# Attention scores as products of 32 rows at four row positions of TensorE, with the step's orders laid out anew

**Profiler page.** The page is one execution under the profiler, slowest core; times in us unless marked ns, Lnnn a source line. Parts: engine busy times, 40 slices in busy tenths (PEclk is TensorE's granted clock), DMA queues, the critical chain, the costliest instruction groups (busy, mean ns, idle before and its releaser), DMA issues.

```text
span 566.6 us, 13236 instructions
## 1 busy us (share of the span) xinstructions
PE 516.5 (91%) x3198; PEld 446.9 (79%) x3199; DVE 343.3 (61%) x890; ACT 281.5 (50%) x706; POOL 287.7 (51%) x372
## 2 busy tenths in 40 slices
PE   2589999999999889999999988999999999999990
PEld 1457888888888767888888877888888888888880
DVE  1857699889888768573834369356438333455430
ACT  1177888988888533353533255243326232353320
POOL 4141345664656675574865177547627543345221
PEclk9799999999999999999999998999999999999996
DMA  7892001000012120254125660641460312622111
GB/s 226 213 400 125 20 29 30 19 28 28 19 40 39 39 56 12 38 163 119 19 40 147 187 185 9 178 109 28 96 191 9 47 30 35 189 61 38 19 20 17
DMA packets 29547, 46.71 MB, mean 82 GB/s; under 512 B 10150, under 2 KB 25024, under 8 KB 29248
## 3 DMA queue, kind: packets, MB, share of 16 engines
q1 hardware_dynamic: 17888, 35.78, 19.4%
q0 software_dynamic: 8960, 9.51, 10.5%
q10 hardware_dynamic: 2656, 0.91, 0.7%
HBM read 34.58 MB, written 11.61 MB: 82 GB/s over the span
## 4 chain that ended last, share of the span: by engine, by line
PE 73%; DMA 8%; ACT 7%; DVE 4%; issue 4%; POOL 1%; SPq 0%; ACTq 0%; POOLq 0%; DVEq 0%
PE psum L1391 16%; PE psum L1392 15%; PE psum L1393 15%; PE psum L1254 6%; DMA w_raw<-in_experts 5%; PE psum L1290 5%; PE psum L1440 5%; PE psum L1270 3%; PE psum L1346 3%; ACT p_sb L757 2%; PE psum L1261 2%; DMA wk<-in_wkT 2%; ACT uT L746 2%; PE psum L1249 1%; PE psum L1453 1%
## 5 line engine op out<-in xcount | busy, mean ns | idle before, releaser
L1391 PE MATMUL psum<-w_hi,tb_hi 128*128 (+1 forms) x288 | 116.9, 406 | 1.0 <-issue 0.3
L1393 PE MATMUL psum<-w_hi,tb_lo 128*128 (+1 forms) x288 | 112.6, 391 | 0.0
L1392 PE MATMUL psum<-w_lo,tb_hi 128*128 (+1 forms) x288 | 112.6, 391 | 0.0
L786 ACT ACTIVATE silu<-psum 128x512 f32<-128x512 f32 x72 | 43.1, 599 | 134.1 <-PE psum L1393 128.5
L1391 PE MATMUL psum<-w_hi,aT_hi 128*128 (+1 forms) x288 | 85.3, 296 | 4.3 <-DVE aT_lo L1044 4.3
L1044 DVE TENSOR_TENSOR aT_lo<-psum,aT_hi 128x512 fp32r<-128x512 f32 x72 | 46.5, 686 | 59.6 <-ACT aT_hi L791 49.6
L1392 PE MATMUL psum<-w_lo,aT_hi 128*128 (+1 forms) x288 | 82.2, 285 | 0.0
L1393 PE MATMUL psum<-w_hi,aT_lo 128*128 (+1 forms) x288 | 82.0, 285 | 0.0
L674 POOL DMA_INDIRECT out_x<-o_sb,add_at x36 | 59.5, 1653 | 34.6 <-POOL add_at L672 30.9
L757 ACT ACTIVATE p_sb<-s_sb,s_negmax 128x77 f32<-128x77 f32 x256 | 65.5, 355 | 0.0
L1039 DVE TENSOR_TENSOR act<-psum,silu 128x512 f32<-128x512 f32 x72 | 49.4, 687 | 24.2 <-PE psum L1393 16.7
(11 more groups left out here) (184 smaller groups left out, 1007.1 us busy)
## 6 DMA issues: line engine op xcount, KB each, us to landing
w_raw<-in_experts SPq DMA_DIRECT2D x24, 768.0 KB
w_raw<-in_experts SPq DMA_DIRECT2D x2, 3072.0 KB, 18.2
z_rows<-zeros SPq DMA_DIRECT2D x1, 2176.0 KB, 8.4
x_sb<-in_x SPq DMA_DIRECT2D x8, 256.0 KB, 5.2
z_rows<-rows SPq DMA_DIRECT2D x16, 128.0 KB
out_x<-x_sb SPq DMA_DIRECT2D x16, 128.0 KB
ceil_f<-in_mask ACTq DMA_DIRECT2D x2, 308.0 KB, 11.1
out_x<-o_sb,add_at POOLq DMA_INDIRECT x36
```

The source lines that it names most:

```text
L786: nc.scalar.activation(silu[:, half, :], bank[half_banks(b, half)[0]], ACT.Silu).then_inc(silu_done, 1)
L1391: nc.tensor.matmul(dst, hi, weights(w_hi, slot, at, cols), start=first, stop=False)
L1392: nc.tensor.matmul(dst, hi, weights(w_lo, slot, at, cols), start=False, stop=False)
L1393: return nc.tensor.matmul(dst, lo, weights(w_hi, slot, at, cols), start=False, stop=last)
```

**Starting point.**

| | before |
|---|---|
| median of 3 runs | 567.1 us (566.13 to 570.14) |
| profiled execution: time, span | 568.2 us, 566.6 us |
| TensorE busy | 516.5 us (91% of the span) |
| VectorE busy | 343.3 us (61%) |
| ScalarE busy | 281.5 us (50%) |
| GpSimd busy | 287.7 us (51%) |
| chain that ended last | TensorE 73%, DMA 8%, ScalarE 7%, VectorE 4%, issue 4% |

**Computes.**

```python
def _L0_xattn_ref(query, key, value, mask, Wq, bq, Wk, bk, Wv, bv, Wo, bo):
    def proj(x, W, bias):
        return (x @ W.T + bias).reshape(b, -1, H, D_K).transpose(0, 2, 1, 3)
    Q, K, V = proj(query, Wq, bq), proj(key, Wk, bk), proj(value, Wv, bv)
    scores = jnp.einsum('bhqd,bhkd->bhqk', Q, K) / np.sqrt(D_K)
    scores = jnp.where(mask[:, None, :, :] == 0, NEG, scores)
    attn = jax.nn.softmax(scores, axis=-1)
    x = jnp.einsum('bhqk,bhkd->bhqd', attn, V).transpose(0, 2, 1, 3).reshape(b, -1, D_MODEL)
    return x @ Wo.T + bo

# _L0_ffn_ref
h = x + jnp.einsum('bsh,oh->bso', _layer_norm(x, ln1_g, ln1_b), attn_w)
t = _layer_norm(h, ln2_g, ln2_b).reshape(-1, H)
logits = jnp.einsum('th,eh->te', t, gate_w)
top_vals, top_idx = jax.lax.top_k(logits, TOP_K)
comb = zeros.at[arange, top_idx].add(softmax(top_vals))
for e in range(NUM_EXPERTS):
    g = jnp.einsum('th,ih->ti', t, gate_proj[e])
    u = jnp.einsum('th,ih->ti', t, up_proj[e])
    out = out + comb[:, e:e + 1] * jnp.einsum('ti,hi->th', silu(g) * u, down_proj[e])
return h + out

# the whole
x = x + _L0_xattn_ref(_layernorm(x), ctx, ctx, mask, ...)
x = x + _L0_ffn_ref(_layernorm(x), ...)
```

**Change tried.** The rows of the weights and biases of queries and keys are put in another order on the host, so that the heads 4g to 4g+3 lie in the rows 32g to 32g+31 of the two halves. A score product then takes 32 rows of the queries and of the keys, at one of four row positions, for a pair of heads, and writes to the bank of that position: eight products of 154 columns into banks 0 to 3, for four products of 154 to 462 columns into banks 0 to 2. The copies of the keys that are zero outside of a head fall from 16 to 4. VectorE takes out the scores and finds the maxima as 8 and 8 heads. As the scores take four banks, the other stages change banks (output product in 4, mixing product and logits in 5, values in 7), the orders of TensorE, ScalarE and VectorE in a step change with their waits, and so do banks and waits of the first experts' blocks.

```diff
@@ -30,12 +30,15 @@
 TOKENS = BATCH * SEQ
 TILES = TOKENS // P
 HALF_HEADS = HEADS // KD
-BANK_HEADS = 512 // KEYS
+ROW_TILES = 4
+BANK_HEADS = HEADS // ROW_TILES
+PAIR = BANK_HEADS // KD
 SCORES = HEADS * KEYS
-FULL_BANKS = HEADS // BANK_HEADS
+FULL_BANKS = ROW_TILES // 2
 FULL_HEADS = FULL_BANKS * BANK_HEADS
-RANKS_AT = (HEADS - FULL_HEADS) * KEYS
+RANKS_AT = BANK_HEADS * KEYS
 CHUNKS = -(-SCORES // P)
+OUT_BANK, VALUE_BANK, MIX_BANK = 4, 7, 5
 LOGITS_AT = HEADS * (HD + 1)
...
@@ -415,15 +420,11 @@
 
         def half_banks(b, half):
 
-            return (2, 4) if early(b) and number(b) == 0 and half == 1 else (2 * half, 2 * half + 1)
+            return 2 * half, 2 * half + 1
 
         def aT_bank(b, half):
 
-            return 7 if early(b) and number(b) == 0 and half == 1 else 4 + half
-
-        def y_bank(b):
-
-            return 5 if early(b) and number(b) == 0 else 7
+            return 3 if early(b) and number(b) == 0 and half == 1 else 4 + half
 
...
@@ -714,22 +715,27 @@
                 if within(t3, TILES):
                     weights_out(0)
                     weights_out(1)
+                if within(t1, TILES):
+                    act_e.wait_ge(xnT_ps, number(t1) + 1)
+                    nc.scalar.activation(xnT[:, t1[1], :, :], bank[6][:, 0:D], ACT.Copy).then_inc(xnT_done, 1)
                 if within(t7, SILU_TILES):
                     act_e.wait_ge(gap_done, number(t7) + 1)
                     nc.scalar.activation(e2[:, t7[1], :], gap[:, t7[1], :], ACT.Exp).then_inc(e2_done, 1)
-                if within(t4, TILES):
-                    act_e.wait_ge(oT_ps, number(t4) + 1)
-                    nc.scalar.activation(oT[:, t4[1], :, :], bank[7][:, 0:D], ACT.Copy).then_inc(oT_done, 1)
-                if within(t1, TILES):
-                    act_e.wait_ge(xnT_ps, number(t1) + 1)
-                    nc.scalar.activation(xnT[:, t1[1], :, :], bank[6][:, 0:D], ACT.Copy).then_inc(xnT_done, 1)
                 if within(t3, TILES):
                     weights_out(2)
+                if within(t5, TILES):
+                    act_e.wait_ge(uT_ps, number(t5) + 1)
+                    for k in range(KD):
+                        nc.scalar.activation(uT[:, t5[1], k, :], bank[MIX_BANK][:, k * P:(k + 1) * P], ACT.Identity,
+                                             bias=vecs[:, b1_c, k:k + 1], scale=vecs[:, g1_c, k:k + 1]).then_inc(uT_done, 1)
                 if within(t6, TILES):
                     act_e.wait_ge(tT_ps, number(t6) + 1)
                     for k in range(KD):
-                        nc.scalar.activation(tT[:, t6[1], k, :], bank[3][:, k * P:(k + 1) * P], ACT.Identity,
+                        nc.scalar.activation(tT[:, t6[1], k, :], bank[VALUE_BANK][:, k * P:(k + 1) * P], ACT.Identity,
                                              bias=vecs[:, b2_c, k:k + 1], scale=vecs[:, g2_c, k:k + 1]).then_inc(tT_done, 1)
+                if within(t4, TILES):
+                    act_e.wait_ge(oT_ps, number(t4) + 1)
+                    nc.scalar.activation(oT[:, t4[1], :, :], bank[OUT_BANK][:, 0:D], ACT.Copy).then_inc(oT_done, 1)
                 if within(t1, TILES):
                     act_e.wait_ge(q_ps, number(t1) + 1)
                     for m in range(KD):
...
                     nc.scalar.activation(weights(w_hi, 0, at, cols), weights(w_raw, 0, at, cols), ACT.Copy).then_inc(hi_first, 1)
-                if within(t5, TILES):
-                    act_e.wait_ge(uT_ps, number(t5) + 1)
-                    for k in range(KD):
-                        nc.scalar.activation(uT[:, t5[1], k, :], bank[5][:, k * P:(k + 1) * P], ACT.Identity,
-                                             bias=vecs[:, b1_c, k:k + 1], scale=vecs[:, g1_c, k:k + 1]).then_inc(uT_done, 1)
                 if within(t0, TILES):
                     par = t0[1]
                     act_e.wait_ge(sh_done, number(t0) + 1)
@@ -878,27 +879,53 @@
                     if isinstance(number(t5), int) and number(t5) == 0:
                         dve.wait_ge(xb_done, 4)
                     dve.wait_ge(wo_ps, number(t5) + 1)
-                    nc.vector.tensor_tensor(of(x1_sb, t5), bank[7][:, 0:D], of(x1_sb, t5), ALU.add).then_inc(x1_done, 1)
-                if within(t0, TILES):
-                    norm_moments(0, t0)
+                    nc.vector.tensor_tensor(of(x1_sb, t5), bank[OUT_BANK][:, 0:D], of(x1_sb, t5), ALU.add).then_inc(x1_done, 1)
+                if within(t7, TILES):
+
+                    par, n = t7[1], number(t7) + 1
+                    logits = bank[MIX_BANK][:, LOGITS_AT:LOGITS_AT + EXPERTS]
+                    wait_apart(dve, lg_ps, n, dve_met)
+                    nc.vector.max(top[:, par, :], logits).then_inc(top_done, 1)
                 if within(t5, TILES):
                     wait_apart(dve, x1_done, number(t5) + 1, dve_met)
                     norm_stats(1, of(x1_sb, t5), t5)
-                    norm_moments(1, t5)
                 if within(t0, TILES):
-                    norm_shift(t0)
+                    norm_moments(0, t0)
+                if within(t7, TILES):
+                    wait_apart(dve, top_done, n, dve_met)
+                    nc.vector.max_index(top_i[:, par, :], top[:, par, :], logits).then_inc(topi_done, 1)
                 if within(t6, TILES):
                     dve.wait_ge(aw_ps, number(t6) + 1)
                     wait_count(dve, acc_done, number(t6) - 1)
-                    nc.vector.tensor_tensor(h[:, t6[1], :], bank[5][:, 0:D], xf[:, t6[1], :], ALU.add).then_inc(h_done, 1)
+                    nc.vector.tensor_tensor(h[:, t6[1], :], bank[MIX_BANK][:, 0:D], xf[:, t6[1], :], ALU.add).then_inc(h_done, 1)
+                if within(t5, TILES):
+                    norm_moments(1, t5)
+                if within(t7, TILES):
+                    dve.wait_ge(topi_done, n)
+                    nc.vector.tensor_copy(top_f[:, par, :], top_i[:, par, 0:TOPK]).then_inc(topf_done, 1)
+                if within(t6, TILES):
                     dve.wait_ge(h_done, number(t6) + 1)
                     norm_stats(2, h[:, t6[1], :], t6)
+                if within(t7, TILES):
+                    nc.vector.tensor_tensor(gap[:, par, :], top[:, par, 1:2], top[:, par, 0:1], ALU.subtract).then_inc(gap_done, 1)
+                    dve.wait_ge(topf_done, n)
+                    nc.vector.tensor_tensor(hot[:, par, :, :], expert_f[:, :].unsqueeze(1).to_broadcast([P, TOPK, EXPERTS]),
+                                            top_f[:, par, :].unsqueeze(2).to_broadcast([P, TOPK, EXPERTS]), ALU.is_equal).then_inc(hot_done, 1)
+                if within(t0, TILES):
+                    norm_shift(t0)
+                if within(t7, TILES):
+                    dve.wait_ge(hot_done, n)
+                    nc.vector.tensor_tensor(chosen[:, par, :], hot[:, par, 0, :], hot[:, par, 1, :], ALU.add).then_inc(chosen_done, 1)
+                if within(t6, TILES):
                     norm_moments(2, t6)
+                if within(t7, TILES):
+                    dve.wait_ge(chosen_done, n)
+                    nc.vector.tensor_tensor(before[:, 1 - par, :], before[:, par, :], chosen[:, par, :], ALU.add).then_inc(before_done, 1)
                 if within(t4, TILES):
...
                                             o_rec[:, t4[1], :].unsqueeze(2).to_broadcast([P, HEADS, HD]), ALU.mult).then_inc(o_done, 1)
-                if within(t5, TILES):
-                    norm_apply(1, xf[:, t5[1], :], of(x1_sb, t5), t5, xf_done)
-                if within(t7, TILES):
...
-                    nc.vector.tensor_tensor(before[:, 1 - par, :], before[:, par, :], chosen[:, par, :], ALU.add).then_inc(before_done, 1)
+                if within(t5, TILES):
+                    norm_apply(1, xf[:, t5[1], :], of(x1_sb, t5), t5, xf_done)
...
@@ -948,10 +954,10 @@
                             psum[:, 0:FULL_BANKS, 0:BANK_HEADS * KEYS].rearrange("p g (s k) -> p g s k", s=BANK_HEADS),
                             of(ceil_f, t2).unsqueeze(1).unsqueeze(1).to_broadcast([P, FULL_BANKS, BANK_HEADS, KEYS]), ALU.min).then_inc(s_done, 1)
                     else:
-                        rest = HEADS - FULL_HEADS
                         nc.vector.tensor_tensor(
-                            s3[:, FULL_HEADS:HEADS, :], psum[:, FULL_BANKS, 0:rest * KEYS].rearrange("p (s k) -> p s k", s=rest),
-                            of(ceil_f, t2).unsqueeze(1).to_broadcast([P, rest, KEYS]), ALU.min).then_inc(s_done, 1)
+                            s3[:, FULL_HEADS:HEADS, :].rearrange("p (g s) k -> p g s k", g=FULL_BANKS),
+                            psum[:, FULL_BANKS:ROW_TILES, 0:BANK_HEADS * KEYS].rearrange("p g (s k) -> p g s k", s=BANK_HEADS),
+                            of(ceil_f, t2).unsqueeze(1).unsqueeze(1).to_broadcast([P, FULL_BANKS, BANK_HEADS, KEYS]), ALU.min).then_inc(s_done, 1)
 
                 def maxima(part):
...
```

(134 more changed lines are left out.)

**Estimate beforehand.** It took TensorE to bound the attention steps, busy 9.97 us of 10.25. From 567.1 us it subtracted 9 for the steps and 1 for the start and added 1 for the drain: 558 us, range 550 to 565 us.

**After the run.** New time over old: 0.9841, so faster.

| | before | after |
|---|---|---|
| median | 567.47 us (566.13 to 570.14, 4 runs) | 558.36 us (557.24 to 560.79, 4 runs) |
| ratio | | 0.9841, 95% interval 0.9813 to 0.9870 |
| profiled execution: time, span | 568.2, 566.6 us | 557.24, 555.7 us |
| TensorE, VectorE, ScalarE busy | 516.5, 343.3, 281.5 us | 496.5, 331.6, 283.5 us |
| chain that ended last: TensorE, VectorE, GpSimd, issue | 73%, 4%, 1%, 4% | 54%, 10%, 5%, 11% |

The kernel became 9.1 us faster, 1.6%. Times and ratios are those of fast runs alone; only the variant with more work on VectorE had slow ones, two of ten, and its median is given without them.

What follows compares the result with a forecast made beforehand.

Steps and rivals of the forecast that it cites:

- TensorE bounds the steps, and the scores are on its path: Attention steps: TensorE busy 9.97 us of a 10.25 us step, its next work starting 2.16 us after the scores.
- The score stretch falls to about 1 us: Attention steps: scores start to next TensorE work falls from 2.16 to about 1 us, estimated between 0.54 and 1.65.
- The bound taken from the short value products: Score passes: each costs at least a short value product, 1.03 us for ten, so sixteen take 1.65 us.
- TensorE at 8.8 us busy a step: Attention steps: TensorE's busy time falls by about 1.2 us a step, to 8.8 us.
- VectorE and ScalarE, with their work unchanged at 9.1 us and some waits, then bound the step at 9.5 to 9.6 us: Attention steps: these two engines, about 9.1 us busy plus some waits, set the new step, 0.7 us shorter.
- 9 us from 13 steps of 0.7 us: Attention steps: about 13 full steps, each 0.7 us shorter, save 9 us.
- The start gives 1 us: Before the first step: masked key copies fall from 5.62 to 1.4 us, but value chunks wait on memory; 1 us saved.
- The drain loses 1 us: After the full attention steps: other waits and orders cost 1 us.
- The strongest way to the other side, a loop between the engines that makes steps longer: Attention steps: new order makes engines wait in a loop, each step 0.5 us longer, 574 us; chance of slower 0.09.

Runs made afterwards that it cites:

- all rows: The changed kernel with row positions undone: same eight products and new orders, each over all 128 rows, with sixteen masked key copies; 565.85 us, ratio 0.9979.

**Why the prediction was right, and which of its steps were not.**

The main cause of the 9.1 us is the row positions. TensorE set the pace of the attention steps before, at 9.97 us busy of 10.25, and products of 32 rows at four positions took the score stretch (from the start of the scores to the next work on TensorE) from 2.16 to 0.74 us. With the row positions undone, in the new orders and banks and with the sixteen masked copies of the keys that this needs, the stretch was 2.18 us, a step 10.11 us and the kernel 565.85 us, a ratio to the kernel before of 0.9979 with an interval that holds 1. Of the 0.64 us that a full step lost (10.22 to 9.58), 0.53 go with the row positions and 0.11 with the new orders. With the sixteen copies put back but the row positions kept, the kernel took 561.12 us: 4.7 us of the gain belong to the row positions with everything else in the program alike, although the granted clock over 20 to 60 us was lower in the faster of the two (0.74 against 0.91). The other 2.8 us, up to 558.36, lie between two kernels whose ratios' intervals overlap, and whose granted clocks differ (below).

Point by point:

- **TensorE bounds the steps, and the scores are on its path.** Right. The kernel with all rows shows it once more: there TensorE was busy 9.93 us a step (59.56 us in six).
- **The score stretch falls to about 1 us.** Right in kind, too high by a third: 0.74 us. The bound taken from the short value products, 0.10 us a pass, does not hold where passes use different row positions; sixteen passes in 0.74 us are 0.046 us each. The side-by-side running is shown by a kernel with all scores at one position, where the same sixteen passes took 2.29 us. The Trainium skill, "TensorE: Matmul & The Clock Gate", section "Measured speedup vs the span model", gives 3.07 times for four row tiles of 512 columns. Here it was 2.18 / 0.74 = 2.9 times with 154 columns, which is close to it.
- **TensorE at 8.8 us busy a step.** Right: 8.74.
- **VectorE and ScalarE, with their work unchanged at 9.1 us and some waits, then bound the step at 9.5 to 9.6 us.** The size is right, 9.58 us, but the way to it is not, and that they agree is in part luck. VectorE's operations are as long as before (added up one by one, 65.8 and 65.6 us in six steps), but in the new orders they overlap more, and its busy time is 8.64 us a step, 0.5 us less. The waits beside it are larger than the 0.4 to 0.5 us foreseen: 0.88 us a step for the roots that GpSimd computes for it. The two add up to 9.52 us. For VectorE the bound is shown: one more operation of 0.67 us lengthened a step by 0.58 us and made the kernel 569.9 us. One of 0.36 us on ScalarE left the step at 9.59 us, although ScalarE has the most busy time, 9.23 us of 9.75. Busy time alone did not tell which engine is the next bound; the waits did. That GpSimd's roots are part of the path is read from the waits; no run made them faster.
- **9 us from 13 steps of 0.7 us.** About right in the sum. The eleven steps from the fifth scores to the last gave 0.64 us each, 7.0 us, and the fourteen from the second scores on gave 8.6 us in the profiled executions.
- **The start gives 1 us.** In the profiled executions the second scores came 2.1 us earlier, but no run shows that the shorter start is worth this or the 1 us. The mechanism was as foreseen: the copies of the keys took 4.15 us less, and VectorE then waited 4.47 us for the value chunks. With the sixteen copies put back the value chunks (25.93 us) and the second scores (31.70 us) came no later than in kernels with four copies (24.70 to 26.55, and 30.48 to 32.33 us). The kernel took 561.12 us, 2.8 us more, with overlapping intervals, and its granted clock over 20 to 60 us was 0.74 instead of 0.87. Two kernels with four copies had 0.74 as well, and their fifth scores came later still.
- **The drain loses 1 us.** Measured 0.8 us, from 10.7 us ahead at the last scores to 9.9 at the third expert block. The reason that the traces show is another one than the waits and orders named: for some 3.5 us after 198.7 us TensorE ran at half its clock (below). From the last scores to the third expert block it took 39.98 us before and 40.80 now, and 39.24 us with the scores ordered by position, where the clock was 1.00 over 190 to 215 us. With all rows it took 40.65 us at the same clock of 1.00, so the clock is not the only thing that moves it.
- **The strongest way to the other side, a loop between the engines that makes steps longer.** It did not come: a step takes 9.58 us and not above 10.25. What sets the pace now is VectorE with GpSimd's roots in the middle of its order. VectorE waited for GpSimd in every step, no wait of it for TensorE is listed in six steps, and with all scores issued twice the step stayed at 9.59 us, while TensorE's waits for VectorE shrank from 5.3 to 2.0 us in six steps.

So the sum came out at 558 against 558.4 us with the main terms, the relief of TensorE and the pace of the next bound, about right; how that pace is made up, what the start is worth and why the drain loses were not.

Of 1.42 us a step that TensorE was relieved of, 0.64 came through. The rest is now room on TensorE: it did 0.53 us more a step without any cost. Not tried was the new score layout in the old orders, as the fourth score bank takes the place of the bank that held values and logits, and the old order of the stages does not fit the banks that are left. So what the row positions give without the new orders, which took 0.5 us a step off VectorE's busy time, is not shown.

**What to carry to other kernels.**

When small products of 32 rows follow each other on a full TensorE, put them at different row positions: it took the stretch to a third here, and only because the positions differ, not because the rows are fewer. Before counting on the whole relief, look for the next path through the step, with its waits across engines, not for the engine with the next highest busy share. A small operation of the same length added to each engine in turn shows within a few runs which one it is. Before a few us of a difference are put down to a change, compare the granted clock of the two traces stretch by stretch.

**What the runs showed of the hardware.**

- **The order of issue did not matter for the overlap.** Four positions in turn took 0.74 us and the two products of a position one after the other 0.76 us, against 2.29 us at one position.
- **A change between 128 and 32 rows cost about 0.1 us.** From the start of the last twenty value products to the first scores it was 2.25 us where the scores had 32 rows (102.12 to 104.37, and 104.13 to 106.38) and 2.15 us where they had 128 (97.85 to 100.00); and sixteen passes at one position took 2.29 us against 2.18 us over all rows. It is an inference from these stretches. The Trainium skill, "TensorEngine Tiling (Array Packing)", section "Key Properties", says that a change of tiling mode drains the engine, with which this agrees. Issuing the scores twice cost 0.53 us and not 0.74, of which one such change would explain 0.1; the rest is not explained.
- **The clock fell in the middle of dense work.** In the changed kernel's trace the granted clock was 0.51, the lower level of 1.2 GHz, from 198.70 to 202.20 us, while TensorE was busy all the time; the products of 256 columns then started every 0.213 us, and every 0.12 us before and after. In the 10 us ahead of it TensorE had several idle gaps of 0.4 to 0.9 us at the end of the attention steps. The row of that stretch:

```profile
198.70:202.20 3.50, 3.50 (x20) 3.50 (x19) 1.52 (x9) 0.00 (x0) 2.74 (x5) 0.51 0.11 38
```

At half speed for 3.5 us it cost some 1.7 us, an estimate. The granted clock over 190 to 215 us was 0.93 in this kernel, with sixteen copies, with the scores issued twice and with more work on ScalarE, and 1.00 in the kernel before, with all rows, with the scores ordered by position and with more work on VectorE. From the last scores to the third expert block the kernel with the scores ordered by position took 39.24 us, the changed one 40.80.
- **The clock in the start differed from kernel to kernel, and the times with it.** The granted clock over 20 to 60 us was 0.87 in the changed kernel and with the scores issued twice (fifth scores at 57.04 and 58.16 us), 0.79 with more work on ScalarE (60.01), and 0.74 with sixteen copies, with the scores ordered by position and with more work on VectorE (60.21, 61.51, 61.14). The second scores of all six lie within 1.9 us. Of the four runs of the changed kernel the three with a mean clock of 0.974 to 0.977 took 557.24 to 559.10 us and the one with 0.965 took 560.79.
